# The second sixteen-head attention of an eight-layer block: how late expert results are fetched, and where deviations and statistics stand

### What does this kernel compute?

```python
x = x + tanh(g_ffn[1]) * L1_ffn(layernorm(x), ...)         # 16 experts, each token picks two
x = x + tanh(g_xattn[2]) * L2_xattn(layernorm(x), ctx, ...)

def L2_xattn(x_q, x_kv, W_q, b_q, W_k, b_k, W_v, b_v, W_out, b_out):   # 16 heads of 8
    q, k, v = x_q @ W_q.T + b_q, x_kv @ W_k.T + b_k, x_kv @ W_v.T + b_v
    scores = einsum('bhqd,bhkd->bhqk', heads(q), heads(k)) / sqrt(8)
    ctx = einsum('bhqk,bhkd->bhqd', softmax(scores), heads(v))
    return merge(ctx) @ W_out.T + b_out
```

### What was edited?

The late results get three slots in place of two (in both attentions that fetch them). In the second sixteen-head attention GpSimd fetches batches 0, 1 and 2 before the pipeline starts, and in each step makes the deviation first and then fetches; the keys of batch 0 are spread one step sooner, behind the first deviation. On VectorE adding the late results and taking the statistics moves from ahead of the maxima to behind the second maximum of the step. Six dummy products of 128 by 512 in TensorE's first steps (`apart`, `behind`) go.

```diff
+LATE = 3
-    k.late = sb("late_results", [T, 2, 2, LINE])
+    k.late = sb("late_results", [T, LATE, 2, LINE])
 def fetch(pool, b):
-        wait(pool, s.late, b - 1)
+        wait(pool, s.late, b + 1 - LATE)
         for j in range(2):
-            nc.gpsimd.indirect_dma_start(k.late[:, b % 2, j, :], None, k.regions[layer],
-                                         bass.IndirectOffsetOnAxis(k.slots[:, b, j:j + 1], 0)).then_inc(ld.late[b % 2], 16)
+            nc.gpsimd.indirect_dma_start(k.late[:, b % LATE, j, :], None, k.regions[layer],
+                                         bass.IndirectOffsetOnAxis(k.slots[:, b, j:j + 1], 0)).then_inc(ld.late[b % LATE], 16)
 def add_late(dve, b):
-        wait(dve, ld.late[b % 2], 32 * (B // 2 * layer + b // 2 + 1))
+        wait(dve, ld.late[b % LATE], 32 * ((B - b % LATE + LATE - 1) // LATE * layer + b // LATE + 1))
...
# TensorE
-            def apart(b, sl):
-                if b == 0:
-                    keep_warm(nc, k, MB, 512, 2)
-
-            def behind(b, sl):
-                if b in (0, 2):
-                    keep_warm(nc, k, MB, 512, 3 if b else 1)
-
             walk(pe, [(out_T, 5), (scores(0), 2), (qkv, 1), (out, 5), (pv, 4), (scores(2), 2),
-                  (probs(0), 3), (output_transpose, 4), (probs(2), 3), (apart, 1), (in_T, 0), (behind, 0)]
+                  (probs(0), 3), (output_transpose, 4), (probs(2), 3), (in_T, 0)]
                  if project else
...
# VectorE
-            walk(dve, [(shift(1), 4), (norm_in, 1), (stats_in, 0), (maximum(0), 3), (add, 6), (shift(0), 3),
-                  (maximum(1), 3), (divide, 5)]
+            walk(dve, [(shift(1), 4), (norm_in, 1), (maximum(0), 3), (add, 6), (shift(0), 3),
+                  (maximum(1), 3), (stats_in, 0), (divide, 5)]
                  if project else
...
# GpSimd
             def fetched(b, sl):
-                fetch(pool, b)
+                if b >= LATE:
+                    fetch(pool, b)
+
+            def first_keys(b, sl):
+                if b == 0:
+                    spread_keys(b, sl)
+
+            def next_keys(b, sl):
+                if b:
+                    spread_keys(b, sl)
 
             if not project:
                 first_load.gpsimd(pool)
                 begin(pool)
-            walk(pool, [(fetched, -1), (dev_in, 0), (spread_values, 3), (spread_keys, 1), (bias, 4)]
+            else:
+                for b in range(LATE):
+                    fetch(pool, b)
+            walk(pool, [(dev_in, 0), (first_keys, 0), (fetched, -1), (spread_values, 3), (next_keys, 1), (bias, 4)]
                  if project else
```

More of the change, by code:

```diff
@@ L373, in fetch @@
                 pool.wait_ge(ld.stored[slot], blocks_stored(layer + 1, slot))
-        wait(pool, s.late, b - 1)
+        wait(pool, s.late, b + 1 - LATE)
         for j in range(2):
-            nc.gpsimd.indirect_dma_start(k.late[:, b % 2, j, :], None, k.regions[layer],
-                                         bass.IndirectOffsetOnAxis(k.slots[:, b, j:j + 1], 0)).then_inc(ld.late[b % 2], 16)
+            nc.gpsimd.indirect_dma_start(k.late[:, b % LATE, j, :], None, k.regions[layer],
+                                         bass.IndirectOffsetOnAxis(k.slots[:, b, j:j + 1], 0)).then_inc(ld.late[b % LATE], 16)
     def add_late(dve, b):
-        wait(dve, ld.late[b % 2], 32 * (B // 2 * layer + b // 2 + 1))
+        wait(dve, ld.late[b % LATE], 32 * ((B - b % LATE + LATE - 1) // LATE * layer + b // LATE + 1))
         for j in range(2):
             wait(dve, s.half, b + 1) if j else None
-            nc.vector.scalar_tensor_tensor(k.x[:, b, :], k.late[:, b % 2, j, 0:D], k.shares[:, j, b:b + 1], k.x[:, b, :],
+            nc.vector.scalar_tensor_tensor(k.x[:, b, :], k.late[:, b % LATE, j, 0:D], k.shares[:, j, b:b + 1], k.x[:, b, :],
                                            ALU.mult, ALU.add).then_inc(s.late if j else s.half, 1)
@@ L2242, in flamingo_layers @@
         ld.stored = [ctx.enter_context(nc.semaphore(f"dma_sorted_{n}")) for n in range(RING)]
-        ld.late = [ctx.enter_context(nc.semaphore(f"dma_late_{n}")) for n in range(2)]
+        ld.late = [ctx.enter_context(nc.semaphore(f"dma_late_{n}")) for n in range(LATE)]
         ld.circ = [ctx.enter_context(nc.semaphore(f"dma_circulants_{n}")) for n in range(4)]
```

### What did one profiled run look like?

The page is one execution under the profiler, slowest core; times in us unless marked ns, Lnnn a source line. Parts: engine busy times, 40 slices in busy tenths (PEclk is TensorE's granted clock), DMA queues, the critical chain, the costliest instruction groups (busy, mean ns, idle before and its releaser), DMA issues. The chain is left out here.

```text
span 884.0 us, 21279 instructions
## 1 busy us (share of the span) xinstructions
PE 770.3 (87%) x6465; PEld 582.4 (66%) x6465; DVE 585.9 (66%) x1759; ACT 497.0 (56%) x1344; POOL 423.4 (48%) x744
## 2 busy tenths in 40 slices
PE   8999996998889999999888878999978867579991
PEld 3666663998457877778757654666667645459991
DVE  8799983344567877877755558999757546633333
ACT  3676772775267667667735634777743412236663
POOL 5457764001544556565452347665146507714441
PEclk9999996999999999999989989999988855569996
DMA  9999941331000000000004511000000421112215
GB/s 315 384 407 403 284 196 44 89 94 51 19 13 14 11 24 26 15 26 14 14 29 117 149 43 29 23 20 15 1 1 8 138 72 44 46 50 66 72 50 158
DMA packets 69998, 78.97 MB, mean 89 GB/s; under 512 B 13184, under 2 KB 59408, under 8 KB 69632
## 3 DMA queue, kind: packets, MB, share of 16 engines
q1 hardware_dynamic: 57392, 61.17, 21.2%
q0 software_dynamic: 6368, 13.38, 5.0%
q10 hardware_dynamic: 6128, 3.06, 1.2%
HBM read 31.61 MB, written 45.96 MB: 88 GB/s over the span
## 5 line engine op out<-in xcount | busy, mean ns | idle before, releaser
L1510 PE MATMUL banks<-exps,work 128*128 128x128 f32 x718 | 107.6, 287 | 13.5 <-ACT exps L1570 10.0
L344 POOL DMA_INDIRECT routed_region<-routed_lines,line_slots x96 | 96.3, 1003 | 29.1 <-issue 25.3
L1510 PEld LDWEIGHTS banks<-exps,work 128*128 128x128 f32 x718 | 93.0, 197 | 19.7 <-ACT exps L1570 15.7
L875 ACT ACTIVATE probs_keymajor<-banks 128x512 f32<-128x512 f32 x128 | 69.5, 595 | 34.2 <-PE banks L642 34.2
L746 DVE TENSOR_REDUCE small<-banks 128x8 f32<-128x1024 f32 x64 | 77.5, 1211 | 3.6 <-PE banks L613 2.3
L279 POOL TENSOR_TENSOR small<-small,half_and_eps 128x1 f32<-128x1 f32 x128 | 73.5, 574 | 10.1
L755 DVE TENSOR_TENSOR exps<-banks,small 128x1024 f32<-128x1024 f32 x64 | 77.7, 1214 | 0.3
L376 POOL DMA_INDIRECT late_results<-routed_region,line_slots x64 | 63.9, 999 | 24.8 <-issue 23.8
L606 PE MATMUL banks<-work 32*128 32x512 f32 x256 | 72.1, 639 | 0.3 <-issue 0.3
L642 PE MATMUL banks<-consts,exps 128*128 128x128 f32 x512 | 68.5, 277 | 3.4 <-ACT work L906 2.0
L642 PEld LDWEIGHTS banks<-consts,exps 128*128 128x128 f32 x512 | 55.6, 142 | 20.6 <-issue 12.5
(11 more groups left out here) (275 smaller groups left out, 1860.6 us busy)
## 6 DMA issues: line engine op xcount, KB each, us to landing
routed_region<-mid SPq DMA_DIRECT2D x52, 528.0 KB, 6.7
exps<-routed_region SPq DMA_DIRECT2D x125, 66.0 KB, 1.9
weights_f<-in_weights_f SPq DMA_DIRECT2D x1, 4096.0 KB
routed_region<-work SPq DMA_DIRECT2D x63, 64.0 KB, 1.8
weights_f<-in_weights_f SPq DMA_DIRECT2D x3, 1024.0 KB, 11.5
shifted_rows<-work SPq DMA_DIRECT2D x16, 128.0 KB, 1.7
work<-expert_results SPq DMA_DIRECT2D x8, 256.0 KB, 4.0
routed_region<-routed_lines,line_slots POOLq DMA_INDIRECT x96
```

The source lines that it names most:

```text
L344: nc.gpsimd.indirect_dma_start(k.regions[layer % 2], bass.IndirectOffsetOnAxis(k.slots[:, b, j:j + 1], 0), k.line[:, b % LINES, j, :], Non ...
L875: nc.scalar.activation(k.pT[:, g * 512:(g + 1) * 512], bank[:, PT + g % 2, :], ACT.Copy).then_inc(s.pT, 1)
L1510: last = nc.tensor.matmul(bank[:, 2 + m % 4, i * T:(i + 1) * T], tile.weights[:, m % COPIES, i * 128:(i + 1) * 128], tile.gotT[:, m % 2, : ...
```

### How long did it take before?

| | |
|---|---|
| time, median of 3 runs | 886.3 us (884.1 to 887.95) |
| the profiled execution's own time, span | 886.06 us, 884.0 us |
| mean granted TensorE clock | 0.914 |
| PE, DVE, ACT, POOL busy | 770.3, 585.9, 497.0, 423.4 us |
| late results fetched (L376) | 64 indirect DMAs, 32 of them from 516.5 to 605.3 us |
| the second sixteen-head attention | from about 515 us to just beyond 620 us |

### Faster or slower?

The edit cost 0.64% of the run time.

The changed kernel takes 891.7 us (median of 17 runs, 887.22 to 898.44) against 886.3 us (17 runs, 882.14 to 888.9): 1.0064 times the time before, 95% interval 1.0043 to 1.0086. It is slower by about 5.4 us, and its runs spread wider. The profiled execution took 891.78 us, span 889.8 us.

What follows compares the result with a forecast made beforehand. It took the attention's steady steps as bound by VectorE, so only an earlier first maximum could gain: 0.9 plus 2.2 us, 3.1 in all. 886.3 - 3.1 gave 883.2 us, range 880.3 to 887.3.

Steps and rivals of the forecast that it cites:

- the steady steps as bound by VectorE alone: Attention's steady steps: VectorE busy 9.76 of 10 us, TensorE nearly as much; reordering saves nothing while VectorE's work is the same.
- VectorE's first maximum sooner: Start of the attention: first maximum, at 534.66 us before, comes earlier as deviations no longer wait behind fetches; worth 3.1 us.
- Batch 0 was normalised: Start of the attention: GpSimd's six fetches end about when four and a wait did, so batch 0's normalising time is unchanged.
- 0.9 and 2.2 us: Savings on the first and second steps between normalisings, with no fetch between statistics and deviation; 3.1 us together.
- The scores of batch 0: TensorE's first scores in the attention, claimed to be there by 530 us.
- the strongest way to the other side: First batches without dummy products: clock stays about 0.55, VectorE starves about 6 us, giving 889 us; chance of slower 0.11.
- The 4.44 us: Time the dummy products held TensorE at clock 0.55; VectorE did not wait then, so removing them alone gives nothing.
- moved and not removed, worth nothing at the end: Batch 3's statistics on VectorE, some 1.1 us from 533.48, go behind the maxima; claimed effect on the final time: nothing.

### Why was the prediction wrong?

The changed kernel took 891.7 us against 886.3, where 883.2 had been forecast. The main cause that the traces show for the 5.4 us is that adding the late results and taking the statistics, 1.20 us on VectorE, was moved between the second maximum and the division. That place lies on a loop between TensorE and VectorE, which became longer than VectorE's own work: the step of a batch went from 6.70 to 7.08 us, at the full clock of 2.4 GHz in both. From the fourth step to the last maximum the loss is 4.9 us (81.24 to 86.09, and 81.24 to 86.28 in a second pair of traces): 3.5 us in nine steady steps and 1.4 in the last three, as the pipeline empties. With the late adds and statistics put back ahead of the maxima, and all else of the change kept, the step was 6.70 us again; with a small copy of 0.11 us added on the loop it was 7.22, and with a copy of 0.19 us added off the loop it stayed at 7.08.

The times of the whole kernel do not single this cause out. With the late adds and statistics put back ahead of the maxima it took 894.3 us, and with only the six dummy products put back 894.2 us, both against 891.4 us for the kernel before on that chip, and both intervals of the ratio reach to both sides of 1. So the length of the step is shown to be the loop's doing; how much of the whole time each part of the change costs is read from the stretches of the traces.

Point by point:

- The prediction took the steady steps as bound by VectorE alone, so that a reordering there would save nothing while VectorE's work is the same. This is the step that failed. The reordering saved nothing there, but the prediction took this to mean that it costs nothing either. The trace of the kernel before had the answer. The loop runs: transpose of the divided output, scores, projections, values, scores, second maximum, division, and the next transpose starts 0.06 us behind the division. The second half of the scores ended at 588.79 and the maximum on it began at 589.63: 0.84 us of slack in a step of 6.70, so the loop is 5.86 us long. Put 1.20 us into it and it is 7.06; the trace after shows 7.08. The 1.20 us were called "moved and not removed, worth nothing at the end", and their new place was not looked at.
- It expected VectorE's first maximum sooner, 3.1 us of it worth something at the end. The direction held: the first maximum came 14.26 us after the first late fetch in place of 18.14, 3.9 us sooner. That this lies near 3.1 is partly luck. Batch 0 was normalised 8.26 us after the first fetch (8.25 before), as foreseen. The two steps from one normalising to the next, which were to give 0.9 and 2.2 us, gave 0.15 and 1.91 (3.34 to 3.19 and 4.46 to 2.55 us), 2.1 in all; their waits fell from 1.73 and 2.20 us to 0.93 and 1.00. Another 1.2 us came from the moved statistics, which were counted as nothing, and the last 0.6 from a third normalising that took 0.35 in place of 0.99 us. The scores of batch 0, expected by 530 us, ended at 531.11, at the lower clock, and were still there 0.13 us before the maximum began. It was the only large gain in the sum, and it was outweighed.
- It named as the strongest way to the other side that the clock stays low for want of the dummy products and VectorE starves, for 889 us. This happened in part, beside the main cause. In the changed kernel the clock stood at its lower level of 1.2 GHz for some 14 us in one trace and 27 us in the other, and the three steps behind the first maximum took 1.0 and 6.2 us longer than the 18.98 us before. In the second trace these three steps lost more than all the later ones (6.2 against 5.0 us), so in such executions the start costs as much as the main cause does. The wide spread of the changed kernel's runs (887 to 898 us) fits this. That the low clock comes from the missing dummy products is not shown: with them put back, a low stretch of about 14 us came all the same, only later, with waits of 1.47 and 2.12 us. (The 4.44 us that the prediction gave for the dummy products were those of the last three of six; the first three had taken another 2.90 us.)
- Not foreseen at all: the correlation layer, two layers later and with no edit, took 28.4 us in both traces of the changed kernel and 25.0 and 25.7 in both of the kernel before. From 10 to 15 us into it the granted clock was 0.50 where it had been 0.72 and 1.00, but over the whole layer it was about as high as before (0.85 against 0.82 and 0.89). At its end TensorE waited 2.7 and 2.5 us for rows that come by DMA, where it had waited 0.8 and 1.1. What couples this to the change stays open.

The sum of the first trace: 3.9 us won at the first maximum, 1.0 lost in the next three steps, 4.9 from there to the last maximum, 2.8 in the correlation layer and 1.0 in all the rest, which is the 5.8 us between the spans of 889.8 and 884.0 us. The parts cannot be taken for separate offers: the statistics moved alone in the kernel before cost 17 us (908.7 against 891.4), and all of the change but that move gave no gain (894.3 against 891.4 us, the interval of the ratio reaching to both sides of 1), with VectorE held up for 3.64 us ahead of its first maximum by the fetch of batch 3, which is not among the first three.

On the clock, the Trainium skill, page "TensorE: Matmul & The Clock Gate", section "Part 1: The HAM clock gate", names the same two levels, 1.2 and 2.4 GHz. The traces agree: the products that make half of a batch's scores take 1.13 us at a granted clock of 1.00 and 2.08 us at 0.50.

The Trainium skill, page "Perfetto Trace Analysis", section "Optimization Strategy", says that a gap that repeats steadily on the engine that should be saturated can mean too few buffers. Here VectorE's gap of 0.38 us in every steady step came from a loop made by the order of its instructions: the changed kernel already had a slot more than the kernel before, and putting back the order of VectorE alone closed the gap.

### What carries over to other kernels?

In a software pipeline of in-order engines, read the step as the longest of several loops, of which one engine's own work is only one. Before an operation is moved, find for its new place which other engine waits for what follows it, and read the slack of that loop in the trace: here the gap between the end of the scores and the start of the maximum, 0.84 us, against an operation of 1.20 us. An operation may also have been filling a wait in its old place: put behind the division, where it no longer does, the same 1.20 us raised the step to about 8.1 us.

### What did the runs show of the hardware?

- The length of a low-clock stretch is not fixed by the kernel: the same changed kernel stood at 1.2 GHz for about 14 us in one execution and 27 us in another, in the same steps, and three of those steps took 20.02 and 25.13 us.
- TensorE was recorded busy throughout a stretch at the lower level: in the changed kernel's second trace 11.00 of 11 us from 545 to 556 at a granted clock of 0.50 (the ends of its products are modelled).
- A copy of 128 by 128 on VectorE took 0.11 us from its start to the next one's behind the statistics and 0.19 us ahead of a maximum, where 0.26 us had been expected.
